# A selective-scan recurrence on Trainium2: three additions move from VectorE to TensorE and ScalarE, and two products change place in the order

## The chip, the cores and the metric

The program runs on 1 core of one Trainium2 chip. The metric is the device time of one execution in microseconds (us). Five engines run their own instruction streams in order and meet at semaphores: TensorE (PE, with its weight loads as PEld), VectorE (DVE), ScalarE (ACT), GpSimd (POOL) and SyncE (SP), which here only starts DMAs.

## What is computed

Four layers are applied one after the other to `x` of 32 sequences x 256 positions x 128 channels, each as `x = x + layer(layernorm(x))`: linear attention, a gated feed-forward layer, a state-space layer, and the feed-forward layer again. The change touches only the state-space layer. Its core, cut to what matters:

```python
xz = x @ W_in;  xc, z = split(xz)              # 256 + 256 channels
xc = silu(causal_conv4(xc) + conv_b)
B_ssm = (xc @ W_xproj)[..., 16:]               # 16 values per position
delta = softplus(xc @ W_dt + b_dt)
deltaA = exp(delta[..., None] * A);  dx = delta * xc
for t:                                         # 256 steps, state 256 x 16
    s = deltaA_t * s + dx_t[:, :, None] * B_t[:, None, :]
    y_t = einsum('bdn,bn->bd', s, B_t) + Dp * x_t
out = (y * silu(z)) @ W_out
```

## The kernel before

All of `x` stays in SBUF as `x_res` (128 partitions x 16 units x 512 columns). A **unit** is two sequences (512 positions). The state-space layer walks over 16 units; a unit has `NI` = 16 **steps** `k`, each for two of the 16 state numbers (`GS` = 2) of one half `h` of the 256 channels (steps 0 to 7 are half 0, steps 8 to 15 half 1). All of its instructions are written out, with no loop on the chip, and the order on each engine is given by the `if k == ...` lines of the function.

What one step consists of:

- ACT computes two decays, `exps(u, k + 1, g)` (L1278), one step ahead, into a ring of `ND` = 3 buffers: the decay of scan n may be written only once scan n - 3 is done.
- `drive` writes dx times B (128x1024) into `states`: nine of a unit's steps on DVE (L969), seven on POOL (L917, steps 0, 1, 4, 5, 8, 9, 12, placed by `POOL_PLAN`).
- `scan` (DVE, L981): two recurrences of 128x512 each.
- `read` (POOL, L923) multiplies the states of twelve steps by B, and `total` (PE, L1027) turns and sums them into `ps_y`, three steps later. The states of the other four steps (0, 1, 8, 9) are read on PE: `lift` transposes them in four parts t = 0 to 3 (PE, `ps_st`), `copy_lift` brings each part to SBUF (ACT, L1270), `multiply` is the product with a masked B (PE).

Between these steps stands the preparation of the next unit. `silu(u + 1)` is on ACT at k = 2 (two table loads and three activations). On PE, `b_matrix(u + 1)` (k = 4, into `ps_t`, called bank_a in the code, out as `b_t` by `take_b` on ACT, L1242) and `dt_matrix` (k = 4 half 0 into `bank_b`, k = 6 half 1 into `ps_t`). `softplus_dt` on ACT (k = 5 and 7) is four activations: it leaves max(v, 0) in the bank and ln(1 + exp(-|v|)) in `dt_ln1p`. `take_delta` on DVE (L961, k = 6 and 8) adds the two into `delta`. `take_dx` on POOL (L901, k = 10) multiplies both halves by `xc`; ACT copies each half of dx to PSUM (`copy_dx`).

The end of the unit before runs meanwhile: `take_y` gates y (DVE, L990), `turn_y` transposes it (PE, k = 7 and 13, into `bank_b`), `copy_y` copies it (ACT, L1264), `project_out` multiplies by W_out (PE, k = 9, into `bank_b`), and `add_out` adds it to `x_res` (DVE, L994, k = 10). The unit after next enters at k = 9 to 15: normalise, `transpose` (k = 10), `z_matrix` (k = 12 and 14), `conv`.

Of the kernel before, what the change touches and what calls it, by code (L numbers as in the profile page):

```python
# [753 lines left out]
def mamba_layer(nc, layer, x_res, consts, weights, b_dram):  # L754
# [32 lines left out]
    with ExitStack() as ctx:  # L787
# [45 lines left out]
         bm_ready, dt0_ready, dt1_ready, dt_abs, dt_relu, dt_exp, dt_ln, delta_ready, dx_ready,  # L833
# [3 lines left out]
             "delta_ready", "dx_ready", "dx_copied", "y_taken", "y_turned", "y_copied", "out_ready",  # L837
# [54 lines left out]
        def _(pool):  # L892
# [36 lines left out]
            for u in range(NU):  # L929
                for k in range(NI):  # L930
# [9 lines left out]
                    if k == 10 and u + 1 < NU:  # L940
                        take_dx(u + 1)
# [4 lines left out]
        def _(dve):  # L946
# [10 lines left out]

            def take_delta(u, h):
                bank = (bank_b, bank_a)[h]
                dve.wait_ge(dt_ln, DI * u + h + 1)  # L960
                nc.vector.tensor_tensor(delta[:, u % 2, h, :], bank[:], dt_ln1p[:, h, :],  # L961
                                        ALU.add).then_inc(delta_ready, 1)
# [29 lines left out]
            def add_out(u):  # L992
                dve.wait_ge(out_ready, u + 1)
                nc.vector.tensor_tensor(x_res[:, u, :], bank_b[:], x_res[:, u, :], ALU.add).then_inc(x_ready, 1)  # L994

            take_delta(0, 0)
            take_delta(0, 1)
            for u in range(NU):
                nxt = u + 1 < NU
                for k in range(NI):  # L1000
# [11 lines left out]
                    if k == 6 and nxt:  # L1012
                        take_delta(u + 1, 0)
                    if k == 8 and nxt:
                        take_delta(u + 1, 1)
                    if k == 10 and u > 0:
                        add_out(u - 1)
            take_y(NU - 1, 1)
            add_out(NU - 1)

        @block.tensor
        def _(pe):
# [39 lines left out]
            def dt_matrix(u, h):  # L1062
# [7 lines left out]
                op.then_inc(sem, 1)  # L1070

# [50 lines left out]
            def project_out(u):  # L1122
                pe.wait_ge(y_copied, DI * (u + 1))
                for j in range(TU):
                    for h in range(DI):
                        op = mm(bank_b[:, j * P:(j + 1) * P], y_t[:, h, j * P:(j + 1) * P], w_out[:, h, :],
                                h == 0, h == DI - 1)
                op.then_inc(out_ready, 1)
# [10 lines left out]
            dt_matrix(0, 1)  # L1139
            transpose(1)  # L1140
# [6 lines left out]
            for u in range(NU):  # L1147
                nxt, nxt2 = u + 1 < NU, u + 2 < NU
                for k in range(NI):
# [11 lines left out]
                    if k == 4 and nxt:  # L1161
                        b_matrix(u + 1)
# [4 lines left out]
                    if k == 7 and u > 0:  # L1167
                        turn_y(u - 1, 1)
                    if k == 9 and u > 0:
                        project_out(u - 1)  # L1170
                    if k == 10 and nxt2:
                        transpose(u + 2)
                    if k == 12 and nxt2:
# [258 lines left out]
```

## Time and profile before

| | |
|---|---|
| median of 3 runs | 1316.38 us (1316.05 to 1317.76) |
| the profiled execution, its own time | 1316.13 us |
| its span in the trace | 1314.4 us |
| PE busy | 1033.0 us (79%) |
| DVE busy | 1158.5 us (88%) |
| ACT busy | 853.6 us (65%) |
| POOL busy | 1103.0 us (84%) |
| state-space layer | 332.9 to about 1244 us of the span |
| scans (L981) in that layer | 512, 591.2 us busy |
| `take_delta` (L961), both banks | 32, 11.1 + 10.7 us |
| `add_out` (L994) | 16, 10.7 us |

An instruction's busy time overlaps that of the next one by up to a tenth of a microsecond on DVE, ACT and POOL, so sums of busy time are a little above the time that passes; from start to start is what an instruction costs. In the state-space layer the trace repeats from unit to unit: the `add_out` instructions of eleven neighbouring units start 54.61 to 54.65 us apart. So one unit is read closely, and what happens there is multiplied by the number of units.

### The profile page before, as it was taken

What the parts mean: (1) busy time and instruction counts of PE and PEld (TensorE: products, weight loads), DVE (VectorE), ACT (ScalarE), POOL (GpSimd) and SP (SyncE); (2) the same over time, 40 slices, a digit from 0 to 9 for tenths busy, and PEclk for the clock granted to TensorE, in tenths of its full rate; (3) what the DMA queues carried; (4) which work ended last, traced back from release to release, by engine and by line L of the source; (5) the groups of instructions that cost most, each with busy time, mean ns of one, the idle gap of its engine ahead of it and who ended that gap; (6) DMA issues with size and microseconds to landing.
All of it is one profiled execution on the core that took longest, in us unless ns stands there. A gap on an engine that the chain in (4) does not pass through costs nothing. (4 is left out here: it accounts for less than half of the span.)

```text
span 1314.4 us, 19724 instructions
## 1 busy us (share of the span) xinstructions
PE 1033.0 (79%) x6240; PEld 735.3 (56%) x6240; DVE 1158.5 (88%) x1692; ACT 853.6 (65%) x1525; POOL 1103.0 (84%) x803
## 2 busy tenths in 40 slices
PE   5899999779577777877778777787777877775688
PEld 3666666657345555554555545555455554553466
DVE  4999999888279898898988989889898898989788
ACT  3544444377567766778667686676867768665395
POOL 5888878688188988989889898898988989879696
PEclk9999999979877888989889898898988989888889
DMA  4000000000131303113031130311303213030002
GB/s 179 1 1 0 0 0 0 0 1 1 50 150 75 137 1 138 65 74 137 1 138 67 72 137 1 138 72 66 137 1 137 79 60 137 2 137 1 1 33 97
DMA packets 17911, 82.98 MB, mean 63 GB/s; under 512 B 3872, under 2 KB 4640, under 8 KB 9504
## 3 DMA queue, kind: packets, MB, share of 16 engines
q1 hardware_dynamic: 17824, 81.90, 15.8%
q8 instruction: 45, 0.74, 0.2%
q14 instruction: 42, 0.34, 0.1%
HBM read 77.17 MB, written 4.72 MB: 62 GB/s over the span
## 5 line engine op out<-in xcount | busy, mean ns | idle before, releaser
L981 DVE TENSOR_TENSOR_SCAN mamba_states<-mamba_decay,mamba_states 128x512 f32<-128x512 f32 x512 | 591.2, 1205 | 45.9 <-ACT mamba_decay L1278 43.1
L923 POOL TENSOR_TENSOR mamba_states<-mamba_states,mamba_b_all 128x1024 f32<-128x1024 f32 x192 | 451.5, 2367 | 73.5 <-DVE mamba_states L981 73.4
L1278 ACT ACTIVATE mamba_decay<-mamba_delta,mamba_a_neg 128x510 f32<-128x510 f32 x512 | 345.4, 686 | 145.4 <-DVE mamba_states L981 145.1
L917 POOL TENSOR_TENSOR mamba_states<-mamba_dx,mamba_b_all 128x1024 f32<-128x1024 f32 x112 | 264.8, 2386 | 10.4 <-PE mamba_ps_st L1095 10.4
L1027 PE MATMUL mamba_ps_y<-ident,mamba_states 128*128 128x128 f32 x1536 | 209.3, 282 | 40.0 <-POOL mamba_states L923 40.0
L1027 PEld LDWEIGHTS mamba_ps_y<-ident,mamba_states 128*128 128x128 f32 x1536 | 174.1, 145 | 82.3 <-POOL mamba_states L923 54.3
L969 DVE TENSOR_TENSOR mamba_states<-mamba_ps_dx,mamba_b_all 128x1024 f32<-128x1024 f32 x144 | 173.4, 1204 | 3.1 <-ACT mamba_ps_dx L1259 3.1
L1095 PE MATMUL mamba_ps_st<-ident,mamba_states 128*128 128x128 f32 x512 | 87.6, 299 | 89.3 <-ACT mamba_lifted_st L1270 89.3
L625 PE MATMUL att_ps_sum<-att_kv,att_triangle 128*128 128x288 f32 x512 | 142.2, 410 | 18.0 <-POOL att_kv L495 17.2
L495 POOL TENSOR_TENSOR att_kv<-att_qk,att_v_one 128x1152 f32<-128x1152 f32 x64 | 137.7, 2172 | 9.0 <-DVE att_qk L538 7.7
L1095 PEld LDWEIGHTS mamba_ps_st<-ident,mamba_states 128*128 128x128 f32 x512 | 66.3, 155 | 105.6 <-issue 104.1
L625 PEld LDWEIGHTS att_ps_sum<-att_kv,att_triangle 128*128 128x128 f32 x512 | 91.4, 191 | 49.6 <-POOL att_kv L495 21.6
L556 DVE TENSOR_REDUCE att_num_den<-att_prod 128x144 f32<-128x1152 f32 x64 | 91.1, 1423 | 12.2 <-ACT att_prod L719 11.1
L1270 ACT COPY mamba_lifted_st<-mamba_ps_st 128x512 f32<-128x512 f32 x128 | 74.4, 581 | 40.5 <-PE mamba_ps_st L1095 40.4
L547 DVE TENSOR_TENSOR att_prod<-att_ps_sum,att_qk 128x576 f32<-128x576 f32 x128 | 94.4, 738 | 5.4 <-PE att_ps_sum L625 5.4
L1027 PE MATMUL mamba_ps_y<-mamba_d_diag,mamba_xc 128*128 128x128 f32 x256 | 60.0, 411 | 38.8 <-DVE mamba_y_gated L990 38.8
L1027 PEld LDWEIGHTS mamba_ps_y<-mamba_d_diag,mamba_xc 128*128 128x128 f32 x256 | 52.5, 304 | 43.3 <-DVE mamba_y_gated L990 43.3
L1027 PE MATMUL mamba_ps_y<-mamba_lifted_st,mamba_b_diag 128*32 128x128 f32 x1024 | 65.1, 334 | 2.0 <-ACT mamba_lifted_st L1270 1.6
L377 ACT ACTIVATE ffn_xn<-x_res,ffn_shift,ffn_rstd 128x128 f32<-128x128 f32 x128 | 52.6, 484 | 20.4 <-POOL ffn_shift L247 20.4
L1024 PE MATMUL mamba_bank_b<-mamba_xt,conv_w 128*128 128x512 f32 x128 | 59.9, 592 | 0.0
L158 ACT ACTIVATE att_xn<-x_res,att_shift,att_rstd 128x128 f32 (+1 forms) x64 | 26.4, 482 | 50.1 <-POOL att_shift L149 50.1
L1024 PE MATMUL mamba_ps_t<-mamba_xt,conv_w 128*128 128x512 f32 x128 | 57.8, 593 | 0.0
(135 smaller groups left out, 1803.1 us busy)
## 6 DMA issues: line engine op xcount, KB each, us to landing
mamba_b_all<-b_rows SPq DMA_DIRECT2D x64, 1024.0 KB, 8.3
mamba_b_diag<-b_rows SPq DMA_DIRECT2D x64, 64.0 KB, 9.7
out_x<-x_res SPq DMA_DIRECT2D x16, 256.0 KB, 2.0
x_res<-in_x SPq DMA_DIRECT2D x1, 3584.0 KB, 13.7
x_res<-in_x SPq DMA_DIRECT2D x1, 512.0 KB, 4.1
conv_w<-in_conv_w SPq DMA_DIRECT2D x1, 512.0 KB, 4.3
b_rows<-mamba_b_t SPq DMA_DIRECT2D x16, 32.0 KB, 1.6
w_in<-in_W_in SPq DMA_DIRECT2D x1, 256.0 KB, 9.5
```

Of the source, the lines that this page charges most:

```text
L495: nc.gpsimd.tensor_tensor(kv[:, s, t], k.broadcast_to([P, H, HE, HD]), v.broadcast_to([P, H, HE, HD]), ALU.mult).then_inc(kv_ready, 1)
L547: nc.vector.tensor_tensor(out, sums, q.unsqueeze(3).broadcast_to([P, NBK, HB, HE, HD]), ALU.mult).then_inc(prod_ready, 1)
L556: nc.vector.tensor_reduce(num_den[:, t], prod[:, t, :, :, 0:HD + t], AX_X, ALU.add).then_inc(reduced, 1)
L625: op = nc.tensor.matmul(ps_sum[:, n % 2, b, 0:BC], triangle[:], kv[:, s, t, h:h + HB].rearrange("p h e d -> p (h e d)"), start=True, stop= ...
L917: nc.gpsimd.tensor_tensor(pair(k), dx[:, u % 2, h, :].unsqueeze(1).broadcast_to([P, GS, UC]), b_all[:, u % 2, GS * j:GS * (j + 1), :], ALU ...
L923: nc.gpsimd.tensor_tensor(states[:, k % NSC], states[:, k % NSC], b_all[:, u % 2, GS * j:GS * (j + 1), :], ALU.mult).then_inc(read_out, 1)
L969: nc.vector.tensor_tensor(pair(k), ps_dx[:].unsqueeze(1).broadcast_to([P, GS, UC]), b_all[:, u % 2, GS * j:GS * (j + 1), :], ALU.mult).the ...
L981: nc.vector.tensor_tensor_scan(flat, decay[:, n % ND].rearrange("p s t -> p (s t)"), flat, 0.0, ALU.mult, ALU.add).then_inc(scanned, 1)
L1024: return nc.tensor.matmul(out, lhsT, rhs, start=start, stop=stop)
L1027: return nc.tensor.matmul(out, lhsT, rhs, start=start, stop=stop, is_transpose=turned, skip_group_check=True)
L1095: op = nc.tensor.transpose(ps_st[:, b * P:(b + 1) * P], quad(k)[:, c0:c0 + P], consts["ident"][:])
L1278: nc.scalar.activation(decay[:, n % ND, :, 1:SEQ], seqs(delta[:, u % 2, h, :])[:, :, 1:SEQ], ACT.Exp, scale=a_neg[:, h, GS * j + g:GS * j ...
```

## The change

**Additions.** `take_delta` and `add_out` leave DVE. In their place PE adds `dt_ln1p` onto the bank that holds max(v, 0), as one product of 128x512 with the identity matrix (`sum_delta`, k = 7 for half 0, k = 9 for half 1), and ACT copies the bank to `delta` (`copy_delta`, k = 8 and 10). `project_out` begins with the product of `x_res` and the identity into `bank_b`, the products with W_out accumulate onto it, and ACT copies the bank to `x_res` (`copy_out`, k = 12).

**Places.** On PE `b_matrix` stands at k = 3 instead of 4; `turn_y(u - 1, 1)` at 8 instead of 7, `project_out` at 10 instead of 9, `transpose` at 11 instead of 10, `z_matrix(u + 2, 0)` at 13 instead of 12. On ACT `copy_y(u - 1, 1)` stands at 9 instead of 8, `copy_xt` at 12 instead of 11, `copy_z(u + 2, 0)` at 14 instead of 13. On POOL `take_dx` stands at 11 instead of 10, which puts it behind `read(u, 10)`.

```diff
         @block.gpsimd
...
-                    if k == 10 and u + 1 < NU:
+                    if k == 11 and u + 1 < NU:
                         take_dx(u + 1)
         @block.vector
...
-            def take_delta(u, h):
-                bank = (bank_b, bank_a)[h]
-                dve.wait_ge(dt_ln, DI * u + h + 1)
-                nc.vector.tensor_tensor(delta[:, u % 2, h, :], bank[:], dt_ln1p[:, h, :],
-                                        ALU.add).then_inc(delta_ready, 1)
...
-            def add_out(u):
-                dve.wait_ge(out_ready, u + 1)
-                nc.vector.tensor_tensor(x_res[:, u, :], bank_b[:], x_res[:, u, :], ALU.add).then_inc(x_ready, 1)
...
         @block.tensor
...
+            def sum_delta(u, h):
+
+                bank = (bank_b, bank_a)[h]
+                pe.wait_ge(dt_ln, DI * u + h + 1)
+                add(bank[:], consts["ident"][:], dt_ln1p[:, h, :], stop=True).then_inc(delta_summed, 1)
...
             def project_out(u):
                 pe.wait_ge(y_copied, DI * (u + 1))
+                add(bank_b[:], consts["ident"][:], x_res[:, u, :], start=True)
...
-                        op = mm(bank_b[:, j * P:(j + 1) * P], y_t[:, h, j * P:(j + 1) * P], w_out[:, h, :],
-                                h == 0, h == DI - 1)
+                        op = add(bank_b[:, j * P:(j + 1) * P], y_t[:, h, j * P:(j + 1) * P], w_out[:, h, :],
+                                 stop=h == DI - 1)
...
-                    if k == 4 and nxt:
+                    if k == 3 and nxt:
                         b_matrix(u + 1)
...
-                after(act, delta_ready, DI * (u - 1) + h + 1)
+                after(act, delta_summed, DI * (u - 1) + h + 1)
...
+            def copy_delta(u, h):
+
+                bank = (bank_b, bank_a)[h]
+                act.wait_ge(delta_summed, DI * u + h + 1)
+                nc.scalar.copy(delta[:, u % 2, h, :], bank[:]).then_inc(delta_ready, 1)
+
+            def copy_out(u):
+                act.wait_ge(out_ready, u + 1)
+                nc.scalar.copy(x_res[:, u, :], bank_b[:]).then_inc(x_ready, 1)
```

On PE, around k = 3 and 4 of a unit, the order before is this (`ps_st` is written by `lift`, `d_diag` belongs to the skip term that starts the sum of the new half, `b_diag` to `multiply`, `w_b` to `b_matrix`, `w_dt` to `dt_matrix`; the line numbers are those of each kernel):

```order
L1095 MATMUL mamba_ps_st<-ident,mamba_states 128x128 x8
L1027 MATMUL mamba_ps_y<-mamba_d_diag,mamba_xc 128x128 x4
L1027 MATMUL mamba_ps_y<-mamba_lifted_st,mamba_b_diag 32x128 x4
L1024 MATMUL mamba_ps_t<-mamba_xc,w_b 16x512 x2
L1024 MATMUL mamba_bank_b<-mamba_xc,w_dt 128x512 x2
L1095 MATMUL mamba_ps_st<-ident,mamba_states 128x128 x4
```

And after the change:

```order
L1083 MATMUL mamba_ps_st<-ident,mamba_states 128x128 x4
L1006 MATMUL mamba_ps_t<-mamba_xc,w_b 16x512 x2
L1083 MATMUL mamba_ps_st<-ident,mamba_states 128x128 x4
L1009 MATMUL mamba_ps_y<-mamba_d_diag,mamba_xc 128x128 x4
L1009 MATMUL mamba_ps_y<-mamba_lifted_st,mamba_b_diag 32x128 x4
L1006 MATMUL mamba_bank_b<-mamba_xc,w_dt 128x512 x2
L1083 MATMUL mamba_ps_st<-ident,mamba_states 128x128 x4
```

The product with `w_b` now stands between the parts t = 0 and t = 1 of the lift, and no longer between the skip term and the product with `w_dt`.

On ACT, from the second softplus (k = 7) to k = 12, the order before:

```order
L1254 ACTIVATE mamba_dt_ln1p<-mamba_dt_ln1p 128x512
L1278 ACTIVATE mamba_decay<-mamba_delta,mamba_a_neg 128x2x255 x2
L1264 COPY mamba_y_t<-mamba_bank_b 128x512
L1278 ACTIVATE mamba_decay<-mamba_delta,mamba_a_neg 128x2x255 x2
L158 ACTIVATE mamba_xn<-x_res,mamba_shift,mamba_rstd 128x128 x4
L1278 ACTIVATE mamba_decay<-mamba_delta,mamba_a_neg 128x2x255 x3
L1270 COPY mamba_lifted_st<-mamba_ps_st 128x512
```

And after the change:

```order
L1249 ACTIVATE mamba_dt_ln1p<-mamba_dt_ln1p 128x512
L1283 ACTIVATE mamba_decay<-mamba_delta,mamba_a_neg 128x2x255 x2
L1255 COPY mamba_delta<-mamba_bank_b 128x512
L1283 ACTIVATE mamba_decay<-mamba_delta,mamba_a_neg 128x2x255 x2
L1269 COPY mamba_y_t<-mamba_bank_b 128x512
L158 ACTIVATE mamba_xn<-x_res,mamba_shift,mamba_rstd 128x128 x4
L1283 ACTIVATE mamba_decay<-mamba_delta,mamba_a_neg 128x2x255 x2
L1255 COPY mamba_delta<-mamba_ps_t 128x512
L1283 ACTIVATE mamba_decay<-mamba_delta,mamba_a_neg 128x2x255
L1275 COPY mamba_lifted_st<-mamba_ps_st 128x512
```

The two copies of `delta` stand among the decays, one each at k = 8 and k = 10; the copy of y is two decays later than before.

## Rows read from the trace of the kernel before

**Rows 1.** Busy time by engine in one unit: length, PE, PEld, DVE, ACT, POOL, clock, DMA.
```profile
787.35:841.97 54.62, 42.60 (x283) 29.50 (x281) 50.55 (x56) 39.75 (x66) 49.51 (x25) 0.91 0.21 83
```

**Rows 2.** DVE in order of time, steps 5 to 11: start, length, instruction, idle before, releaser.
```profile
766.42 2.33 DVE L981 TENSOR_TENSOR_SCAN mamba_states<-mamba_decay,mamba_states 128x512 f32<-128x512 f32 x2
770.10 1.22 DVE L981 TENSOR_TENSOR_SCAN mamba_states<-mamba_decay,mamba_states 128x512 f32<-128x512 f32 x1 [1.35 <-ACT mamba_decay L1278]
772.40 1.22 DVE L981 TENSOR_TENSOR_SCAN mamba_states<-mamba_decay,mamba_states 128x512 f32<-128x512 f32 x1 [1.08 <-ACT mamba_decay L1278]
774.90 0.69 DVE L961 TENSOR_TENSOR mamba_delta<-mamba_bank_b,mamba_dt_ln1p 128x512 f32<-128x512 f32 x1 [1.28 <-ACT mamba_dt_ln1p L1254]
775.55 2.34 DVE L981 TENSOR_TENSOR_SCAN mamba_states<-mamba_decay,mamba_states 128x512 f32<-128x512 f32 x2
...
781.17 0.67 DVE L961 TENSOR_TENSOR mamba_delta<-mamba_ps_t,mamba_dt_ln1p 128x512 f32<-128x512 f32 x1
781.75 1.22 DVE L969 TENSOR_TENSOR mamba_states<-mamba_ps_dx,mamba_b_all 128x1024 f32<-128x1024 f32 x1
...
787.35 0.67 DVE L994 TENSOR_TENSOR x_res<-mamba_bank_b,x_res 128x512 f32<-128x512 f32 x1
```

**Rows 3.** ACT in order of time, the same unit, steps 2 to 6.
```profile
759.32 0.68 ACT L1231 ACTIVATE mamba_xc<-mamba_bank_b,conv_b 128x512 f32<-128x512 f32 x1
...
768.84 0.57 ACT L1242 COPY mamba_b_t<-mamba_ps_t 16x512 f32<-16x512 f32 x1 [3.08 <-PE mamba_ps_t L1024]
769.32 0.68 ACT L1278 ACTIVATE mamba_decay<-mamba_delta,mamba_a_neg 128x510 f32<-128x510 f32 x1
771.19 0.59 ACT L1270 COPY mamba_lifted_st<-mamba_ps_st 128x512 f32<-128x512 f32 x1 [1.19 <-PE mamba_ps_st L1095]
771.67 0.70 ACT L1278 ACTIVATE mamba_decay<-mamba_delta,mamba_a_neg 128x510 f32<-128x510 f32 x1
772.29 0.68 ACT L1249 ACTIVATE mamba_dt_ln1p<-mamba_bank_b,b_dt 128x512 f32<-128x512 f32 x1
...
774.78 0.67 ACT L1278 ACTIVATE mamba_decay<-mamba_delta,mamba_a_neg 128x510 f32<-128x510 f32 x1
```

**Rows 4.** PE in order of time, the same unit, steps 3 to 5.
```profile
763.61 0.63 PE L1095 MATMUL mamba_ps_st<-ident,mamba_states 128*128 128x128 f32 x4 [4.47 <-ACT mamba_lifted_st L1270]
764.07 1.75 PE L1027 MATMUL mamba_ps_y<-mamba_d_diag,mamba_xc 128*128 128x128 f32 x8
765.75 0.66 PE L1027 MATMUL mamba_ps_y<-mamba_lifted_st,mamba_b_diag 128*32 128x128 f32 x8
766.18 2.62 PE L1024 MATMUL mamba_ps_t<-mamba_xc,w_b 128*16 128x512 f32 x4
768.73 1.98 PE L1024 MATMUL mamba_bank_b<-mamba_xc,w_dt 128*128 128x512 f32 x4
770.55 0.60 PE L1095 MATMUL mamba_ps_st<-ident,mamba_states 128*128 128x128 f32 x4
771.08 0.43 PE L1027 MATMUL mamba_ps_y<-mamba_lifted_st,mamba_b_diag 128*32 128x128 f32 x8
771.44 1.09 PE L1027 MATMUL mamba_ps_y<-ident,mamba_states 128*128 128x128 f32 x8
```

**Rows 5.** Stretches of PE's idle time and of what follows; columns as in rows 1.
```profile
759.14:763.60 4.46, 0.00 (x0) 0.02 (x1) 4.20 (x13) 4.43 (x7) 4.46 (x3) 1.00 0.00 0
763.60:766.18 2.58, 2.57 (x21) 2.28 (x21) 2.58 (x3) 2.16 (x4) 2.58 (x2) 0.63 0.00 0
766.18:768.80 2.62, 2.62 (x11) 0.47 (x4) 2.57 (x3) 0.00 (x0) 2.40 (x6) 0.72 0.00 0
```

**Rows 6.** POOL in order of time, the same unit, steps 6 to 13.
```profile
773.14 4.74 POOL L917 TENSOR_TENSOR mamba_states<-mamba_dx,mamba_b_all 128x1024 f32<-128x1024 f32 x2 [0.38 <-PE mamba_ps_st L1095]
...
784.82 2.39 POOL L901 TENSOR_TENSOR mamba_dx<-mamba_delta,mamba_xc 128x1024 f32<-128x1024 f32 x1
787.52 2.35 POOL L923 TENSOR_TENSOR mamba_states<-mamba_states,mamba_b_all 128x1024 f32<-128x1024 f32 x1 [0.31 <-DVE mamba_states L981]
791.47 2.35 POOL L923 TENSOR_TENSOR mamba_states<-mamba_states,mamba_b_all 128x1024 f32<-128x1024 f32 x1 [1.61 <-DVE mamba_states L981]
...
798.79 2.36 POOL L923 TENSOR_TENSOR mamba_states<-mamba_states,mamba_b_all 128x1024 f32<-128x1024 f32 x1 [1.00 <-DVE mamba_states L981]
```

**Rows 7.** DVE in order of time: the last unit but one, added to `x_res` in the last.
```profile
1219.45 0.69 DVE L994 TENSOR_TENSOR x_res<-mamba_bank_b,x_res 128x512 f32<-128x512 f32 x1 [1.20 <-PE mamba_bank_b L1024]
```

More of the change, by code:

```diff
@@ L832, in mamba_layer @@
         (xt_ready, z0_ready, z1_ready, z0_copied, z1_copied, c0_ready, c1_ready, xc_ready, gate_ready,
-         bm_ready, dt0_ready, dt1_ready, dt_abs, dt_relu, dt_exp, dt_ln, delta_ready, dx_ready,
+         bm_ready, dt0_ready, dt1_ready, dt_abs, dt_relu, dt_exp, dt_ln, delta_summed, delta_ready,
+         dx_ready,
          dx_copied, y_taken, y_turned, y_copied, out_ready, x_ready) = (m.sem(n) for n in (
@@ L836, in mamba_layer @@
              "gate_ready", "bm_ready", "dt0_ready", "dt1_ready", "dt_abs", "dt_relu", "dt_exp", "dt_ln",
-             "delta_ready", "dx_ready", "dx_copied", "y_taken", "y_turned", "y_copied", "out_ready",
+             "delta_summed", "delta_ready", "dx_ready", "dx_copied", "y_taken", "y_turned", "y_copied", "out_ready",
              "x_ready"))
@@ L990, in take_y @@
                 nc.vector.tensor_tensor(y_gated[:], ps_y[:], z_gate[:, u % NZ, h, :], ALU.mult).then_inc(y_taken, 1)
-            def add_out(u):
-                dve.wait_ge(out_ready, u + 1)
-                nc.vector.tensor_tensor(x_res[:, u, :], bank_b[:], x_res[:, u, :], ALU.add).then_inc(x_ready, 1)
-            take_delta(0, 0)
-            take_delta(0, 1)
             for u in range(NU):
@@ L1011, in _ @@
                         front.vector_stats(dve, u + 2)
[L1012 to L1017, printed above, removed]
             take_y(NU - 1, 1)
-            add_out(NU - 1)
         @block.tensor
@@ L1139, in _ @@
             dt_matrix(0, 1)
+            sum_delta(0, 0)
+            sum_delta(0, 1)
             transpose(1)
@@ L1166, in _ @@
                         dt_matrix(u + 1, 1)
-                    if k == 7 and u > 0:
+                    if k == 7 and nxt:
+                        sum_delta(u + 1, 0)
+                    if k == 9 and nxt:
+                        sum_delta(u + 1, 1)
+                    if k == 8 and u > 0:
                         turn_y(u - 1, 1)
-                    if k == 9 and u > 0:
+                    if k == 10 and u > 0:
                         project_out(u - 1)
-                    if k == 10 and nxt2:
+                    if k == 11 and nxt2:
                         transpose(u + 2)
-                    if k == 12 and nxt2:
+                    if k == 13 and nxt2:
                         z_matrix(u + 2, 0)
@@ L1289, in _ @@
             softplus_dt(0, 1)
+            copy_delta(0, 0)
+            copy_delta(0, 1)
             exps(0, 0, 0)
@@ L1318, in _ @@
                         softplus_dt(u + 1, 1)
-                    if k == 8 and u > 0:
+                    if k == 8 and nxt:
+                        copy_delta(u + 1, 0)
+                    if k == 9 and u > 0:
                         copy_y(u - 1, 1)
+                    if k == 10 and nxt:
+                        copy_delta(u + 1, 1)
+                    if k == 12 and u > 0:
+                        copy_out(u - 1)
                     if k == 9 and nxt2:
                         front.scalar_normalise(act, u + 2)
-                    if k == 11 and nxt2:
+                    if k == 12 and nxt2:
                         copy_xt(u + 2)
-                    if k == 13 and nxt2:
+                    if k == 14 and nxt2:
                         copy_z(u + 2, 0)
@@ L1335, in _ @@
             copy_y(NU - 1, 1)
+            copy_out(NU - 1)
 def load_later_weights(sp, ffn_w, mamba_w, d):
```

## The prediction

> **What bounds the kernel now.** The shares of busy time come first: DVE 88%, POOL 84%, both busiest in the state-space layer. Then the busy time within one unit of that layer [rows 1]: of 54.62 us DVE works 50.55, POOL 49.51, PE 42.60, ACT 39.75. So DVE and POOL are nearly level, and neither is full. The instructions in order of time tell why. DVE stands still three times, in steps 6 and 7: 1.35, 1.08 and 1.28 us, always for ACT [rows 2]. ACT is late because it stood idle itself, 3.08 us before `take_b` for the product with `w_b` on PE, and 1.19 us before a lift copy for PE's lift [rows 3]. PE had that product queued behind the skip term, and had stood idle 4.47 us just before, waiting for ACT's copy of lift part 0 [rows 4]. Its input xc was ready at 759.32 + 0.68 = 760.0 [rows 3], so the work was there and the order held it back. POOL's idle time is 0.38 us for a lift and 0.31, 1.61, 1.6 again (step 12, a row like that of 11) and 1.00 us for the scans of steps 10 to 13 [rows 6], 4.9 us in all. It waits for DVE. DVE's timeline is thus what counts, until POOL's 4.9 us are used up.
>
> The sum is made on the profiled execution, 1316.13 us, 0.25 below the median of the runs.
>
> **The work taken from DVE.** From start to start the first addition costs 0.65 us (774.90 to 775.55) and the second 0.58 (781.17 to 781.75) [rows 2]. The one to `x_res` has the same shape and length as the second, 0.67 us, so it is put at 0.58 too. DVE loses 1.81 us a unit. Each addition lay on the path, since DVE is the engine that the others wait for there.
>
> **The product with w_b, one step earlier, and the stall of DVE.** I replay the unit with the new order, from durations in the rows. Up to 763.6 nothing on DVE or ACT changes. PE runs the product with `w_b` from 760.1, in the idle 4.47 us: 2.62 us as it stands in the trace, so it ends by 762.7 and does not delay lift part 1 at 763.61 [rows 4]. `take_b` finds it done and ACT no longer idles 3.08 us: it starts at 768.84 - 3.08 = 765.76, and the decay of step 6 follows at 766.24, done at 766.9. DVE's two scans end at 768.75, so its first stall (1.35) is gone. ACT now waits for lift part 2. On PE this comes after the skip term, part 0's product and the `w_dt` product. Here the clock matters.
>
> Rows at both clocks exist. After the idle stretch the granted clock is 0.63 and then 0.72 [rows 5], a mixture of 1.2 and 2.4 GHz: the skip term's 8 records take 1.75 us, while 8 records of the same shape take 1.09 when the clock is full again [rows 4]. With the product in the middle of the idle stretch, two gaps of about 1 us are left in place of 4.5. I take the full clock: 764.07 + 1.0 (skip) + 0.36 (771.08 to 771.44) + 1.82 (768.73 to 770.55) = 767.25, and the lift of 0.60 ends at 767.85. ACT copies it (0.48, from 771.19 to 771.67), computes a decay (0.62) and the softplus (2.49, from 772.29 to 774.78), and starts the decay of step 7 at 771.5; it is done at 772.2. DVE has finished step 6 at 766.42 + 4 x 1.13 = 770.9, waits 1.3 us, and scans step 7 at 772.2 instead of 775.55. That is 3.35 us gained, in which the first addition's 0.65 is contained. With 0.58 for the second and 0.58 for `x_res` it makes 4.51 us a unit.
>
> By the Trainium skill, "TensorE: Matmul & The Clock Gate", Part 1, throttled is the default and activity releases it. By that rule the work in the hole may well not bring the full clock by 764; the product and the skip term would then run at 1.2 GHz, which is the second case below. Rows 5 agree that the clock is low after the idle stretch, 0.63.
>
> **The added work and its cover.** PE gets three products of 128x512, each half of the 1.82 us that the two with `w_dt` take, 0.91, 2.7 us a unit on an engine with 12 idle. ACT gets three copies at 0.48 us, 1.4 us on an engine with 14.9 idle. Neither is full; what could hurt is where they stand.
> - `sum_delta` 0 needs the softplus (done about 771.5) and stands at k = 7 behind a total; it ends near 776, its copy at k = 8 runs near 779. No wait.
> - Behind that copy are queued the decays of step 10, and `turn_y` on PE waits for it, then `copy_y`, then the output product. `turn_y` would run near 779.3, and ACT reaches `copy_y` at 780.7 after waiting for a scan. No wait.
> - `copy_delta` 1 stands behind decay (11,1), near 784. Its product waits behind the total that needs POOL's read 6, and ends near 782.
> - POOL reads step 10 first (2.35 us) and takes dx next. It is free of drive 12 at 784.82 - 0.4 = 784.4, reads until 786.8, and finds `delta` ready for 2 us. In the trace `take_dx` stood before the read and lay in what would have been idle time; now it lies behind, which costs POOL no more work. dx is needed by the copy at k = 14, some 10 us later.
> - `copy_out` comes at k = 12, and `turn_y(u, 0)` at k = 13 waits for it, one copy (0.48) before. The front's transposes and `z_matrix` move one step back; the convolutions that follow them start after the same copies as before, and PE has its 12 idle us to catch up before `silu`.
> - The DMAs of B start about 3 us earlier. Nothing waits for them now.
>
> At the ends of the layer there are small losses. In the prologue delta of unit 0 passes through PE and ACT (0.91 + 0.58) instead of DVE's 0.69: 0.9 us with handing over. At the end the output product is longer by 0.91, taken as 0.9. One gain: in the last unit DVE waited 1.20 us for the output product [rows 7], and no longer does.
>
> **POOL as the floor.** POOL has 4.9 us idle a unit and DVE's gain is 4.51. So DVE still sets the pace, by 0.4 us a unit. POOL's drives stay ahead: drive 8 ends near 775.1 and DVE wants it near 775.6. If everything else went, POOL would stop it at 15 x 4.9 = 73.5 us, 1242.6.
>
> **The sum.** 15 units (0 to 14 prepare a next one; the output additions of 0 to 14 fall into units 1 to 15): 15 x 4.51 = 67.7. Plus 1.2, minus 0.9, minus 0.9 gives 67.1. 1316.1 - 67.1 = 1249.0 us.
>
> **The rivals.**
> 1. *The clock stays low at the skip term.* Skip 1.68 and product 0.43 as in the trace, so lift part 2 ends at 766.18 + 1.82 + 0.60 = 768.6, 0.75 later, and DVE waits 0.75 more. A unit gains 3.76: 15 x 3.76 - 0.6 = 55.8, 1260.3 us. For it: the row with 0.63. Against it: the new work before.
> 2. *Only the deleted work counts.* ACT's burst between `silu` and the end of the second softplus is the real limit of steps 4 to 8, and the wait for `w_b` turns into waits for lifts, for `dt` and for the new copies; moving the product does not do what it should. Then 15 x 1.81 - 0.6 = 26.6, 1289.5 us. For it: ACT has the three copies more and feeds DVE's three-deep ring. Against: 3.08 us of idle time are in plain sight.
> 3. *POOL's floor.* The lift part 3 is early, the clock is full, the stall of 1.3 us shrinks: 1243 us.
> 4. *Slower: a closed loop through POOL.* Read 6 (POOL), total and `sum_delta` 1 (PE), `copy_delta` 1 (ACT), `take_dx` (POOL) form a ring. POOL has only 0.4 us to spare at the new pace, so if the copy comes later than the end of read 10, all of that wait, W, is lost. My replay leaves 2 us in hand. It decides the sign once W is over 4.9 us, which is when `copy_delta` 1 is about 7 us late, two steps of 3.4 us (two scans and a drive). At three steps (10.1 late, W = 8.1) the time is 1249 + 15 x 8.1 - 6 = 1364 us. Nothing in ACT's rows, where decays wait for DVE in those steps, speaks for such a delay.
> 5. *No change* (within 0.2%): a stall as long as the gain in another place. The profile shows no candidate.
>
> **How the numbers follow.** Forecast 0.50; rival 1 0.20; rival 2 0.12; rival 3 0.08; rival 4 0.05; rival 5 0.05. The range runs from just under POOL's floor, 1241, to 1276, half-way from rival 1 to 2, for a stall that shrinks in part; it leaves out rivals 4, 5 and most of 2. 0.2% (2.6 us) is about what a measurement of this kernel can tell from no change. Faster 0.90, same 0.05, slower 0.05.
>
> **What the profile after would show.** Units 50.1 us apart. No idle time of ACT before `take_b`; a PE gap of 4.5 us split in two around the `w_b` product; a clock near 1.0 from 763.6 on, or 0.63 for rival 1. One stall of DVE, about 1.3 us, in front of the scan of step 7 for a decay, or 2.1 for rival 1. POOL idle for 0.4 us a unit, none of it before `take_dx`. ACT no longer than a few tenths before the three copies. The forecast is wrong if DVE waits in steps 8 to 11 for decays that stand behind a copy, or if scans wait for POOL's drives.

## The result and the profile after

The changed kernel takes 1246.64 us (median of 4 runs, 1244.82 to 1248.94) where the kernel before takes 1316.22 us (4 runs): the ratio is 0.947, with a 95% interval of 0.945 to 0.949. The forecast was 1249.0 us, with a range of 1241 to 1276. The profiled execution took 1245.28 us, of which the trace shows a span of 1243.5 us.

The busy time by engine of one unit, cut at the scan of step 7 (the columns are those of rows 1):

```profile
740.30:790.10 49.80, 41.90 (x288) 28.75 (x286) 48.37 (x52) 40.97 (x69) 49.35 (x26) 0.97 0.22 86
```

A unit takes 49.8 us in place of 54.6 [rows 1]. DVE works 2.2 us less in it, and the idle time of DVE and POOL has nearly gone: POOL works 49.35 us of 49.80.

DVE in order of time, steps 4 to 9 of one unit (start, length, instruction, idle before, releaser; compare rows 2):

```profile
731.14 2.34 DVE L976 TENSOR_TENSOR_SCAN mamba_states<-mamba_decay,mamba_states 128x512 f32<-128x512 f32 x2
733.40 1.20 DVE L964 TENSOR_TENSOR mamba_states<-mamba_ps_dx,mamba_b_all 128x1024 f32<-128x1024 f32 x1
734.51 4.56 DVE L976 TENSOR_TENSOR_SCAN mamba_states<-mamba_decay,mamba_states 128x512 f32<-128x512 f32 x4
740.33 2.34 DVE L976 TENSOR_TENSOR_SCAN mamba_states<-mamba_decay,mamba_states 128x512 f32<-128x512 f32 x2 [1.26 <-ACT mamba_decay L1283]
742.59 1.20 DVE L964 TENSOR_TENSOR mamba_states<-mamba_ps_dx,mamba_b_all 128x1024 f32<-128x1024 f32 x1
743.70 2.33 DVE L976 TENSOR_TENSOR_SCAN mamba_states<-mamba_decay,mamba_states 128x512 f32<-128x512 f32 x2
```

The scans of steps 5 and 6 now run as one group of four. One stall is left, 1.26 us before the scan of step 7 (forecast: 1.3), and its size is nearly the same, 1.21 to 1.26 us, in all 15 units that prepare a next one.

PE over the same time (compare rows 4):

```profile
728.15 1.89 PE L1006 MATMUL mamba_ps_t<-mamba_xc,w_b 128*16 128x512 f32 x4 [1.67 <-ACT mamba_xc L1226]
731.70 0.63 PE L1083 MATMUL mamba_ps_st<-ident,mamba_states 128*128 128x128 f32 x4 [1.66 <-ACT mamba_lifted_st L1275]
732.16 1.06 PE L1009 MATMUL mamba_ps_y<-mamba_d_diag,mamba_xc 128*128 128x128 f32 x8
733.15 0.42 PE L1009 MATMUL mamba_ps_y<-mamba_lifted_st,mamba_b_diag 128*32 128x128 f32 x8
733.51 1.98 PE L1006 MATMUL mamba_bank_b<-mamba_xc,w_dt 128*128 128x512 f32 x4
735.33 0.60 PE L1083 MATMUL mamba_ps_st<-ident,mamba_states 128*128 128x128 f32 x4
```

In place of one gap of 4.47 us there are now two, of 1.67 and 1.66 us, around the product with `w_b`. The skip term takes 1.06 us in place of 1.75. The granted clock of PE after the second gap (columns as in rows 1; compare the 0.63 of rows 5):

```profile
731.70:735.33 3.63, 3.63 (x25) 2.31 (x25) 3.63 (x4) 3.23 (x6) 3.49 (x5) 1.00 0.03 6
```

It is 1.00 in both gaps and in the product between them too, so the clock did not fall here at all. It falls elsewhere in the unit, which the forecast did not have. PE waits 3.44 us for the copy of the first half of `delta`, and behind this gap the granted clock is 0.50 in `turn_y` and 0.81 in the second sum for `delta`:

```profile
747.43 1.09 PE L1106 MATMUL mamba_bank_b<-ident,mamba_y_gated 128*128 128x128 f32 x4 [3.44 <-ACT mamba_delta L1255]
750.01 1.26 PE L1009 MATMUL mamba_ps_t<-mamba_dt_ln1p,ident 128*128 128x512 f32 x2
```

In 13 of the 15 units that second sum takes 1.23 to 1.92 us, where the first takes 1.02. Only in the last of them does ACT wait for it (0.73 us). Over the inner units the mean granted clock rose from 0.90 to 0.96: most of the low clock is gone, and what is left lies where little waits for PE.

ACT (compare rows 3). `take_b` follows the decay before it with no wait; the wait for lift part 2 is 1.04 us; the three new copies stand where they were placed and wait for nothing in this unit:

```profile
733.78 0.57 ACT L1237 COPY mamba_b_t<-mamba_ps_t 16x512 f32<-16x512 f32 x1
734.25 0.67 ACT L1283 ACTIVATE mamba_decay<-mamba_delta,mamba_a_neg 128x510 f32<-128x510 f32 x1
735.97 0.58 ACT L1275 COPY mamba_lifted_st<-mamba_ps_st 128x512 f32<-128x512 f32 x1 [1.04 <-PE mamba_ps_st L1083]
...
746.71 0.57 ACT L1255 COPY mamba_delta<-mamba_bank_b 128x512 f32<-128x512 f32 x1
...
752.18 0.58 ACT L1255 COPY mamba_delta<-mamba_ps_t 128x512 f32<-128x512 f32 x1
...
758.49 0.58 ACT L1259 COPY x_res<-mamba_bank_b 128x512 f32<-128x512 f32 x1
```

POOL (compare rows 6). The dx product starts behind the read of step 10, and of the five waits one of 0.23 us is left:

```profile
752.79 2.38 POOL L924 TENSOR_TENSOR mamba_states<-mamba_states,mamba_b_all 128x1024 f32<-128x1024 f32 x1
755.10 2.40 POOL L902 TENSOR_TENSOR mamba_dx<-mamba_delta,mamba_xc 128x1024 f32<-128x1024 f32 x1
757.41 4.73 POOL L924 TENSOR_TENSOR mamba_states<-mamba_states,mamba_b_all 128x1024 f32<-128x1024 f32 x2
762.38 2.35 POOL L924 TENSOR_TENSOR mamba_states<-mamba_states,mamba_b_all 128x1024 f32<-128x1024 f32 x1 [0.23 <-DVE mamba_states L976]
```

### The profile page after: what moved, and what is told of

It is laid out like the page before. It is cut to its first block and busy times, and to the rows that moved or that the text cites. A ratio compares the mean times of both kernels' runs of the same rounds, so it can differ in the third digit from the quotient of the medians.

```text
span 1243.5 us, 19916 instructions
## 1 busy us (share of the span) xinstructions
PE 1031.8 (83%) x6336; PEld 723.9 (58%) x6336; DVE 1124.5 (90%) x1644; ACT 872.2 (70%) x1573; POOL 1100.7 (89%) x803
## 5 line engine op out<-in xcount | busy, mean ns | idle before, releaser
L1009 PE MATMUL mamba_ps_y<-ident,mamba_states 128*128 128x128 f32 x1536 | 220.7, 292 | 20.8 <-POOL mamba_states L924 20.7
L1009 PEld LDWEIGHTS mamba_ps_y<-ident,mamba_states 128*128 128x128 f32 x1536 | 185.0, 150 | 82.2 <-issue 46.3
L1083 PE MATMUL mamba_ps_st<-ident,mamba_states 128*128 128x128 f32 x512 | 79.6, 279 | 32.1 <-ACT mamba_lifted_st L1275 32.1
L556 DVE TENSOR_REDUCE att_num_den<-att_prod 128x144 f32<-128x1152 f32 x64 | 91.0, 1422 | 12.2 <-ACT att_prod L719 11.1
L1083 PEld LDWEIGHTS mamba_ps_st<-ident,mamba_states 128*128 128x128 f32 x512 | 58.7, 142 | 61.3 <-issue 58.8
L1106 PE MATMUL mamba_bank_b<-ident,mamba_y_gated 128*128 128x128 f32 x128 | 22.8, 308 | 49.0 <-ACT mamba_delta L1255 48.2
L902 POOL TENSOR_TENSOR mamba_dx<-mamba_delta,mamba_xc 128x1024 f32<-128x1024 f32 x16 | 38.1, 2378 | 23.4 <-ACT mamba_delta L1255 23.4
L1009 PE MATMUL mamba_ps_y<-mamba_lifted_st,mamba_b_diag 128*32 128x128 f32 x1024 | 55.0, 287 | 2.1 <-ACT mamba_lifted_st L1275 1.8
```

The costliest lines, as they stand in the source:

```text
L556: nc.vector.tensor_reduce(num_den[:, t], prod[:, t, :, :, 0:HD + t], AX_X, ALU.add).then_inc(reduced, 1)
L1009: return nc.tensor.matmul(out, lhsT, rhs, start=start, stop=stop, is_transpose=turned, skip_group_check=True)
L1083: op = nc.tensor.transpose(ps_st[:, b * P:(b + 1) * P], quad(k)[:, c0:c0 + P], consts["ident"][:])
```

## The experiments

Each time is a median, against 1246.6 for the changed kernel and 1316 to 1318 for the kernel before in the same sessions.

### The change in its parts

**The additions without the product.** This is the changed kernel with the product with `w_b` back at step 4.

```diff
-                    if k == 3 and nxt:
+                    if k == 4 and nxt:
                         b_matrix(u + 1)
```

> The changed kernel with the product with w_b back at step 4; the three additions stay on PE and ACT. My theory: ACT's chain (take_b, lift copy, softplus) holds DVE until the scan of step 7, so the first addition, which stood in front of that scan, was hidden in the stall and only the second addition and the one to x_res gain, 2 x 0.58 us a unit: 15 x 1.16 - 0.6 = 16.8, 1299 us, with ACT idle for about 3 us before take_b again. Rival, each deleted addition counts in full (1.81 us a unit): 1289 us. Rival, the additions alone make the gain: about 1250 us.

Measured: 1308.6 us (1306.1 to 1311.2), ratio 0.994 (0.993 to 0.996). DVE in this kernel, steps 6 and 7, and then ACT's `take_b`:

```profile
766.03 1.22 DVE L976 TENSOR_TENSOR_SCAN mamba_states<-mamba_decay,mamba_states 128x512 f32<-128x512 f32 x1 [2.52 <-ACT mamba_decay L1283]
768.33 1.22 DVE L976 TENSOR_TENSOR_SCAN mamba_states<-mamba_decay,mamba_states 128x512 f32<-128x512 f32 x1 [1.08 <-ACT mamba_decay L1283]
771.48 2.34 DVE L976 TENSOR_TENSOR_SCAN mamba_states<-mamba_decay,mamba_states 128x512 f32<-128x512 f32 x2 [1.93 <-ACT mamba_decay L1283]
```

```profile
764.77 0.57 ACT L1237 COPY mamba_b_t<-mamba_ps_t 16x512 f32<-16x512 f32 x1 [4.10 <-PE mamba_ps_t L1006]
```

The last stall is 1.93 us, which is to the hundredth the 1.28 us of idle time and the 0.65 of the first addition in the kernel before [rows 2]. So that addition was free where it stood: taken away, it leaves a hole of its own size. The time is 9.6 us above the 1299 that this gives. The first stall is longer too, 2.52 for 1.35 us in this unit and 1.95 for 1.46 in the mean of 15 units, which is 7.5 us of it. PE tells why, in the stretch in which the skip term and the product with `w_b` run:

```profile
758.36 1.09 PE L1083 MATMUL mamba_ps_st<-ident,mamba_states 128*128 128x128 f32 x4 [4.63 <-ACT mamba_lifted_st L1275]
759.24 1.92 PE L1009 MATMUL mamba_ps_y<-mamba_d_diag,mamba_xc 128*128 128x128 f32 x8
761.09 0.66 PE L1009 MATMUL mamba_ps_y<-mamba_lifted_st,mamba_b_diag 128*32 128x128 f32 x8
761.52 3.21 PE L1006 MATMUL mamba_ps_t<-mamba_xc,w_b 128*16 128x512 f32 x4
```

The granted clock is 0.50 and 0.58 in the two parts of that stretch, lower than the 0.63 and 0.72 of the kernel before [rows 5], and the product takes 3.21 us for 2.62. It varies from unit to unit: the first stall is 2.4 to 2.6 us in 7 of the 12 inner units, 1.9 in two and 1.0 in three.

**The product without the additions** (the kernel before with `b_matrix` at k = 3).

> The kernel before with one edit: the product with w_b at step 3 instead of 4; the additions stay on DVE. My theory: the scan of step 7 comes 3.35 us a unit earlier, 15 x 3.35 = 50, 1266 us, ACT does not wait before take_b and the clock is full at the skip term. The two parts then add up to the whole (17 + 50 = 67). Rival, the product only fills idle time of PE and DVE's stall stays, for example because DVE then waits at its first addition: 1316 us or up to 10 us less.

Measured: 1279.8 us (1278.0 to 1280.7), ratio 0.972 (0.970 to 0.974). From the scan of step 4 to that of step 7 DVE needs 795.51 to 804.70 = 9.19 us in this trace; in the kernel before it needs 12.50 and in the changed one 9.19. In such a unit the step did all that was expected, up to there. But the time is 14 us above the 1266 expected. DVE, later in the same unit:

```profile
804.06 0.69 DVE L961 TENSOR_TENSOR mamba_delta<-mamba_bank_b,mamba_dt_ln1p 128x512 f32<-128x512 f32 x1 [0.62 <-ACT mamba_dt_ln1p L1254]
...
818.06 0.69 DVE L994 TENSOR_TENSOR x_res<-mamba_bank_b,x_res 128x512 f32<-128x512 f32 x1 [1.47 <-PE mamba_bank_b L1024]
```

PE in front of it:

```profile
812.64 1.97 PE L1027 MATMUL mamba_ps_y<-ident,mamba_states 128*128 128x128 f32 x8 [4.71 <-POOL mamba_states L923]
814.40 3.62 PE L1024 MATMUL mamba_bank_b<-w_out,mamba_y_t 128*128 128x128 f32 x16
```

DVE is 3.3 us ahead at step 7, POOL's reads are not; PE waits 4.71 us for read 6, then does the output product at a granted clock of 0.50 (3.62 us for 2.05), and DVE, which wants to add it at step 10, waits 1.47 us. That is the longest of a pattern of three units, with 1.46, 0 and 0.40 us; up to unit 14 these waits sum to 7.7 us. In 4 of the 15 units, none of which has this wait, the skip term is back at the low clock, and DVE needs 11.1 us in place of 9.19 from step 4 to step 7, another 7.7 us.

The two parts apart gain 7.6 and 36.4 us (against the 1316.2 of before; 8.7 and 37.5 against that session's 1317.3), the whole 69.6. About 25 us belong to neither part alone.

**The output product and its addition later, on DVE.** This kernel is the last one with the output product and its addition moved:

```diff
-                    if k == 10 and u > 0:
+                    if k == 12 and u > 0:
                         add_out(u - 1)
...
-                    if k == 9 and u > 0:
+                    if k == 10 and u > 0:
                         project_out(u - 1)
```

> e2 (the kernel before with the product with w_b at step 3, all additions on DVE) with the output product at step 10 instead of 9 and DVE's addition to x_res at step 12 instead of 10. In e2 DVE waits up to 1.47 us at step 10 for the output product, which PE starts late behind totals that wait for POOL. My theory: with the addition two steps later this wait is gone and what is left to the changed kernel is the second addition and that to x_res, 2 x 0.58 us a unit: 1247 + 17 - 2 (no detour at the ends) = 1262 us. Rival, the wait only moves (to PE's transposes or the low clock of the output product): 1275 to 1280 us, as e2.

Measured: 1262.5 us (1260.2 to 1263.0), as the theory said, 17.3 us under the last one. The wait at step 10 and the low clock at the skip term are both gone, and the two additions that lie on the path are what is left to the changed kernel (15.9 us). These 17.3 us, and about 8 that the longer first stall cost the additions alone, are the 25 that belonged to neither part. So with the right places and no addition moved, 54 of the 70 us are there.

**Delta back on DVE, x_res on PE and ACT.** ACT's two copies of `delta` go with the two sums.

```diff
+                    if k == 6 and nxt:
+                        take_delta(u + 1, 0)
+                    if k == 8 and nxt:
+                        take_delta(u + 1, 1)
...
-                    if k == 7 and nxt:
-                        sum_delta(u + 1, 0)
-                    if k == 9 and nxt:
-                        sum_delta(u + 1, 1)
```

> The changed kernel with the two additions for delta back on DVE at steps 6 and 8; x_res is still added on PE and copied by ACT. My theory: the first addition hides in DVE's stall before the scan of step 7 and costs nothing, the second costs 0.58 us a unit, 15 x 0.58 = 9 us: 1255 us. Rival, both count, 1.23 us a unit: 1265 us. Rival, POOL sets the pace anyway and nothing is lost: 1247 us.

Measured: 1255.0 us (1252.1 to 1255.4), 8.4 us over the changed kernel: one addition of 0.58 us a unit. DVE at steps 6 and 7:

```profile
741.20 0.69 DVE L962 TENSOR_TENSOR mamba_delta<-mamba_bank_b,mamba_dt_ln1p 128x512 f32<-128x512 f32 x1 [0.61 <-ACT mamba_dt_ln1p L1255]
741.86 2.34 DVE L982 TENSOR_TENSOR_SCAN mamba_states<-mamba_decay,mamba_states 128x512 f32<-128x512 f32 x2
```

0.61 us of idle time and 0.66 of addition fill the 1.26 us of the stall. The first addition costs nothing here either.

### The clock apart from the order

```diff
+                    if k == 3 and nxt:
+                        b_product(u + 1)
+                    if k == 4 and nxt:
+                        b_matrix(u + 1)
-                    if k == 3 and nxt:
-                        b_matrix(u + 1)
```

`b_product` is the same two products without the signal.

> The changed kernel with the product with w_b computed at step 3 and again at step 4; only the second one is announced to ACT, so the order is that of e1 and PE's idle stretch is filled as after the change. It parts the clock from the order. My theory: the clock is full at the skip term (1.06 us for 1.75) and in the product (1.9 for 2.62), so ACT's chain starts 1.4 to 1.5 us earlier than in e1: 15 x 1.45 = 22 us under e1, 1277 us. The rest to the changed kernel, about 30 us, is the order alone (the product of 1.9 us out of the way). Rival, the clock has no part in it: as e1, 1299 us.

Measured: 1275.9 us (1275.0 to 1277.2), where 1277 was expected. With work in the idle stretch whose result nobody reads, and 1.9 us a unit more for PE to do, the kernel is 32.7 us faster than without it (1308.6). PE, the same place as above:

```profile
743.53 1.06 PE L1009 MATMUL mamba_ps_y<-mamba_d_diag,mamba_xc 128*128 128x128 f32 x8
744.52 0.42 PE L1009 MATMUL mamba_ps_y<-mamba_lifted_st,mamba_b_diag 128*32 128x128 f32 x8
744.76 1.88 PE L1006 MATMUL mamba_ps_t<-mamba_xc,w_b 128*16 128x512 f32 x4
```

1.06 us for 1.92, 0.42 for 0.66, 1.88 for 3.21; the granted clock is 1.00 in this stretch. From the start of lift part 1 to that of part 2 PE needs 5.32 us, against 7.55 without the discarded product in the mean of 15 units: 15 x 2.23 = 33.4 us, which is the gain. What remains to the changed kernel is 29.3 us. The order, the product out of the way of lift part 2, accounts for 15 x 1.69 = 25.4 of them (5.32 to 3.63 us in the same stretch); most of the rest lies behind the last scan, which is 4.8 us longer in this trace: there the low clock fell on other work (see the end of the section on the prediction).

### DVE, POOL, or both

Four kernels ask what bounds the changed one. First the stall of DVE is shortened by one more product at step 3.

```diff
-                    if k == 4 and nxt:
+                    if k == 3 and nxt:
                         dt_matrix(u + 1, 0)
```

> The changed kernel with the first product with w_dt moved from step 4 to step 3 too, behind the product with w_b and into the rest of PE's idle stretch. The lift of part 2 then ends about 1.7 us earlier, and DVE's stall of 1.26 us before the scan of step 7 should be gone. My theory: POOL, which has 0.2 us idle a unit in the changed kernel, becomes the bound and lets only 15 x 0.25 = 4 us through: 1243 us. Rival, DVE's stall is what counts: 15 x 1.2 = 18 us, 1229 us.

Measured: 1248.2 us (1247.3 to 1249.1), no gain. The stall falls from 1.26 to 0.57 us, not to nothing: what is left of it is the softplus on ACT (2.5 us), since the decay in front of the softplus itself waits 0.32 us for a scan to free its buffer. And DVE now waits for POOL's drive of step 8, 0.45 to 0.52 us in 13 units:

```profile
740.95 2.34 DVE L976 TENSOR_TENSOR_SCAN mamba_states<-mamba_decay,mamba_states 128x512 f32<-128x512 f32 x2 [0.57 <-ACT mamba_decay L1283]
743.20 1.20 DVE L964 TENSOR_TENSOR mamba_states<-mamba_ps_dx,mamba_b_all 128x1024 f32<-128x1024 f32 x1
744.92 2.34 DVE L976 TENSOR_TENSOR_SCAN mamba_states<-mamba_decay,mamba_states 128x512 f32<-128x512 f32 x2 [0.52 <-POOL mamba_states L918]
```

Then POOL is made lighter: this kernel masks B in only 32 of the 512 columns and leaves the rest of the mask out, which takes 0.26 us for 1.26.

```diff
-                    nc.gpsimd.tensor_tensor(blocks(b_diag[:, u % 2, i, :]), blocks(b_diag[:, u % 2, i, :]),
-                                            same_t[:].unsqueeze(1).broadcast_to([P, UC // TB, TB]),
+                    nc.gpsimd.tensor_tensor(b_diag[:, u % 2, i, 0:TB], b_diag[:, u % 2, i, 0:TB], same_t[:],
```

> The changed kernel with less work on POOL: the mask of B is applied to 32 of 512 columns only (the rest of the mask is left out, so its results differ), about 1.1 us less on POOL a unit. My theory: DVE with its stall of 1.26 us still sets the pace, POOL's idle time grows from 0.2 to about 1.3 us a unit and the time stays, 1246 us, at most 3 us less. Rival, POOL already sets the pace: 15 x 1.1 = 16 us, 1230 us.

Measured: 1247.3 us (1244.7 to 1247.8), no gain either. The unit stays at 49.80 us, and POOL's saving shows as waiting. Its reads in this kernel, and then in the changed one (sum, times, longest):

```profile
POOL mamba_states L923 <- DVE mamba_states L975: 27.3, 38, 1.7
POOL mamba_states L924 <- DVE mamba_states L976: 13.0, 24, 1.4
```

Both edits together:

> Both: the first product with w_dt at step 3 and the shortened mask (its results differ, as the mask is left out for 480 of 512 columns). My theory (DVE and POOL are level after the change, and either alone gives nearly nothing): DVE loses its stall of 1.26 us and POOL 1.1 us a unit, so the unit falls to about 48.6 us: 15 x 1.2 = 18 us, 1229 us. Rival, a third limit (ACT's chain or PE) stands close behind: about 1243 us.

Measured: 1237.3 us (1236.3 to 1239.0), 9.4 us under the changed kernel. Alone each gives nothing, together they give something: the limits are level. But it is half of the 18 us expected. The reason is the 0.57 us that stay of the stall, in every unit: 1.26 - 0.57 = 0.69, and 15 x 0.69 = 10.4 us. The rival, a third limit close behind, holds for that half.

**A version that computes all.** The product with `w_dt` stands at step 3 again, and the inverse square root of the layer norm leaves POOL:

```diff
+    def scalar_rstd(self, act, u):
...
+        act.wait_ge(self.eps_ready, u + 1)
+        after(act, self.xn_ready, u)
+        nc.scalar.activation(self.rstd[:], self.var_eps[:], ACT.Ln).then_inc(self.log_ready, 1)
+        act.wait_ge(self.log_ready, u - 1)
+        nc.scalar.activation(self.rstd[:], self.rstd[:], ACT.Exp, scale=-0.5).then_inc(self.rstd_ready, 1)
...
                     if k == 7 and nxt:
                         softplus_dt(u + 1, 1)
+                    if k == 7 and nxt2:
+                        front.scalar_rstd(act, u + 2)
```

> A version that may beat both kernels, and computes all: as e4 (first product with w_dt at step 3), and the inverse square root of the layer norm moves from POOL (1.01 us a unit) to two small activations on ACT (ln, then exp of -0.5 of it) behind the second softplus. My theory: POOL's limit falls by 1.0 us a unit as in e6, so the time is e6's, 1238 us, 0.6 us a unit under the changed kernel. Rival, the two activations delay the decays of steps 9 to 10 and cost as much as POOL gains: 1247 us.

Measured: 1238.6 us (1236.7 to 1239.7), ratio to the kernel before 0.940 (0.938 to 0.941), which lies below the changed kernel's interval of 0.945 to 0.949. It is the fastest kernel of the study that computes all. The two activations on ACT, in its rows:

```profile
739.47 0.19 ACT L165 ACTIVATE mamba_rstd<-mamba_var_eps 128x4 f32<-128x4 f32 x1
739.69 0.21 ACT L167 ACTIVATE mamba_rstd<-mamba_rstd 128x4 f32<-128x4 f32 x1
739.80 1.28 ACT L1308 ACTIVATE mamba_decay<-mamba_delta,mamba_a_neg 128x510 f32<-128x510 f32 x2
```

0.33 us from start to start on ACT stand for 1.01 us on POOL. Without the `w_dt` product at step 3, the same move gives nothing:

> The changed kernel with only the inverse square root on ACT instead of POOL; the products on PE stay in place. My theory: as e5, DVE with its stall sets the pace and POOL's lighter load shows as idle time: 1247 us within 2. Rival, ACT's two added activations are on the path: up to 15 x 0.45 = 7 us more.

Measured: 1248.2 us (1247.9 to 1251.4), as its theory said.

### The ring through POOL

```diff
-                    if k == 10 and nxt:
+                    if k == 11 and nxt:
                         copy_delta(u + 1, 1)
```

> The changed kernel with the second copy of delta on ACT at step 11 instead of 10, behind the copy of lift part 0. It tests the ring through POOL (the rival on the slow side) from near: the copy then ends near 758.1 in the trace of the changed kernel, where POOL starts take_dx at 755.1, so POOL would wait W = 3.0 us a unit. My theory: POOL has 0.2 us to spare and all of W but that is lost, 15 x 2.8 = 42 us, 1289 us. Rival, the wait is covered by what follows: 1247 to 1255 us.

Measured: 1280.3 us (1278.7 to 1282.3), 33.7 us more than the changed kernel, for one copy of 0.58 us that stands one step later. What POOL waited for:

```profile
POOL mamba_dx L902 <- ACT mamba_delta L1255: 62.6, 16, 23.5
```

Without the 23.5 us at the start of the layer it is 39.1 us in 15 units, 2.6 each, of which 2.25 a unit are in the time. DVE waits in turn for POOL's drives, 23.5 us in 27 places. The mechanism is that of the slow rival; W came out at 2.6 and not at 3.0 us.

```diff
-                    if k == 11 and u + 1 < NU:
+                    if k == 10 and u + 1 < NU:
                         take_dx(u + 1)
```

> The changed kernel with POOL's product for dx back in front of the read of step 10. delta is complete at 752.76 in the trace of the changed kernel and POOL is free at 752.8, so it should not wait: my theory says no difference, 1246 us within 2. Rival, the copy and POOL meet too closely and each unit loses some 0.5 us: 1254 us.

Measured: 1248.7 us (1243.9 to 1249.8), no difference that can be told. On this side the ring has slack.

## Why the prediction was right

The time lay 2.4 us under the forecast, and the mechanism that makes the gain is the one forecast. Some of its steps missed. Point by point:

- **The addition in front of step 7 is contained in the 3.35 us.** The sum has this right, and it is shown twice: the stall of the kernel without the product's move is longer by exactly the addition (1.93 = 1.28 + 0.65), and putting both additions for delta back costs 8.4 us, one and not two. The prediction's sentence that each addition lay on the path is wrong for this one: it stood in front of a scan whose decay was not ready.
- **The product with w_b in the hole.** Right. From the scan of step 4 to that of step 7 the time fell from 12.50 to 9.19 us, 3.31 where 3.35 was forecast. The first two stalls are gone, the last is 1.26 for 1.3. The product took 1.89 us and not the 2.62 that it was given, and the gaps beside it are 1.67 and 1.66 us and not about 1; neither touches the sum, as lift part 1 waits for ACT.
- **The clock.** Right that it is full at the skip term (1.00, 1.06 us). The forecast took it as the more likely of two cases with rows that bear on it only from near. Its weight is shown by the product computed twice: 32.7 us. In the kernel before the clock is still 1.00 in the gap of 4.46 us and 0.63 right behind it [rows 5]; in the changed one it is 1.00 in both gaps, in the product and behind them. So the product did not bring the clock back, it kept it from falling. By the Trainium skill, "TensorE: Matmul & The Clock Gate", Part 1, the default is throttled and activity releases it; the traces agree in that the low clock came at the end of PE's idle time or behind it (gaps of 4.47 us, and of 1.25 and 2.55 us close together, before; one of 3.44 us at `turn_y` in the changed kernel), but not behind the two gaps of 1.67 us with 1.9 us of work between them.
- **The second addition and that to x_res, 0.58 us each.** Right for both by the kernels with additions on DVE: 8.4 us for one; and 15.9 for two, in the one with the output product late.
- **The sum per unit, 4.51 us.** This is the term that was mis-sized: from unit 0 to unit 14 a unit fell by 4.75 us (54.63 to 49.87, from the starts of the scan of step 7). The 0.24 us more are small waits of DVE: the six scans of steps 13 to 15 took 7.00 us in the kernel before and take 6.79 now, and the step that ends with the scan of step 4 is 0.08 us shorter. 15 x 0.24 = 3.6 us. The first of the two is a second place in which the clock had been low and which the forecast did not see. The skip term of the other half, near step 12, takes 2.08 us before and 1.06 after, and in the kernel before `copy_y` then waits for PE in front of the decay of step 15:

```profile
792.03 2.08 PE L1027 MATMUL mamba_ps_y<-mamba_d_diag,mamba_xc 128*128 128x128 f32 x8 [2.55 <-DVE mamba_y_gated L990]
799.77 0.59 ACT L1264 COPY mamba_y_t<-mamba_bank_b 128x512 f32<-128x512 f32 x1 [0.48 <-PE mamba_bank_b L1118]
756.46 1.06 PE L1009 MATMUL mamba_ps_y<-mamba_d_diag,mamba_xc 128*128 128x128 f32 x8
```

  The new place of `copy_z` is not the cause: in both kernels that leave it at step 13 and move the product with `w_b`, the wait is gone too (from the scan of step 14 to that of step 15 2.23 us, before 2.42).
- **The losses at the ends.** Forecast 0.9 and 0.9 us. DVE's first drive of the layer came 1.4 us later (366.08 for 364.68): the second sum, on which it waits, ran at a granted clock of 0.67 and took 1.57 us. The first, at 1.00, took 1.13; in the stream such a product takes 1.02 us, or the 0.91 of the forecast from start to start. The tail is 0.74 us longer from the last gating to DVE's first instruction of the next layer (5.92 for 5.18).
- **The new copies and `take_dx` wait for nothing.** Right in the trace, but for 0.73 us in unit 14. The sums were priced at the full clock, and the second one had it in two units only, at no cost, since its copy comes later; and with the kernel that has one copy a step later, the 2 us in hand are shown to be real and narrow.
- **POOL as the floor, 0.4 us away.** Right in kind: POOL waits 0.2 us a unit. The experiments say it more strictly: less POOL work alone gives nothing, less stall alone gives nothing, both give 9.4 us.

Of the rivals, "only the deleted work counts" is refuted, since deleting it alone gives 0.6%. The low clock at the skip term is refuted for the changed kernel and is what happens without the product's move. The rows that the prediction shows did not settle which of these two cases would come; its choice of the full clock was a judgement that came true, and 11 us hung on it. What I got wrong was in the experiments: that the two parts of the change add up. They do not, for the move of the output product from step 9 to 10 and of its addition from 10 to 12 belongs to the gain too. The prediction listed these moves under cover and not under gain: it took x_res's addition at its 0.58 us, while left in its old place it would have cost a wait of up to 1.47 us in addition. POOL's floor of 1243 us was not reached, as the stall of 1.26 us stayed, and the slow ring costs time only once a copy stands a step later.

The changed kernel's runs spread over 4.1 us, against 1.9 before, with a mean clock of 0.949 in the two fastest and 0.944 to 0.945 in the two slowest. The traces show one place where such a difference arises. The output product of the last unit, which everything behind it waits for, ran at a granted clock of 1.00 in the changed kernel's trace, and from the last gating's end to the end of `copy_out` 4.92 us passed. With `take_dx` one step earlier the same instructions ran at 0.56 and it took 7.80 us. The stretch behind the last scan is 80.0 us long in the one and 82.8 in the other, and up to 84.8 in the other kernels. That the two longer runs lost their 3 us there fits, but there is no trace of them. A difference of up to 3 us between two kernels here says nothing about their units. The larger ones stand within the layer too: from the first scan to the last, the kernel with the product at 3 and the short mask is 11.9 us shorter than the changed one, and the one that computes all 9.9.

## What to carry to other kernels

An instruction on the busiest engine costs nothing if it stands in front of a wait that another engine ends, so before moving work away ask for each instruction where it stands; deleting 1.81 us a unit from DVE gave 0.5 us a unit, and moving one product by one step on PE, an engine with 12 us idle, gave 2.4 us alone. By the Trainium skill, "Perfetto Trace Analysis", Optimizing Scalar/DVE Operations, offloading to ScalarE may make sense where DVE is saturated; here DVE was busy 50.6 of 54.6 us, and of three additions two paid (15.9 us) and the one in front of a wait paid nothing. When one stall is removed, look at once for the consumer that now comes too early (here the addition of the output product). Look also where the new work leaves a gap on PE, since the low clock moves with the gaps. When two engines are level, test both limits together, since each alone shows nothing.

## What the runs showed of the hardware that was not expected

- Work whose result is thrown away can pay. Filling an idle stretch of 4.5 us on PE with 1.9 us of it made the kernel 32.7 us faster, 2.5%. That is about what the instructions behind the stretch had been longer at the low clock (2.23 us a unit), as they all stood on the path.
- The low clock lasts for a different part of the work from unit to unit, with the same order in every unit. In the kernel without the product's move the granted clock over the 6.37 us behind the gap is 0.54 in one unit and 0.78 in the next, and the first stall 2.52 us in the one and 1.00 in the other.
- A product of 128x512 with the identity, accumulated onto a bank that ACT had written, takes 1.02 us in a stream at the full clock, 1.13 us where it stands alone, and 1.92 us at a granted clock of 0.50.
